# Layer 3 of a four-layer model: experts over 640 places each, rows moved by indirect transfers

## The diff under test

All 2,048 tokens are normalised, and transposed, in a block ahead of layer 3's loop; their routing is computed inside the first batch. In that batch 32 indirect transfers (16 tiles, two choices) scatter normalised rows to a buffer in device memory that has 640 places for each expert (320 for each choice). In batches 1 to 4 two experts a batch are computed, over their 640 places alone: load, transpose, up, down, bias, store. In batches 5 to 7 32 indirect transfers gather the rows back, and VectorE adds them with their weights. The loop is written out, the layer-1 weights' memory is released ahead of layer 3, and a block of another layer empties the places ahead of time.

```diff
+SLOTS3 = E3 * 2 * CAP3
 def layer3(...):
+                EXPERT_BATCHES = range(1, 1 + E3 // 2)
+                GATHER_BATCHES = range(1 + E3 // 2, B)
-                PIECES = [(e, c) for e in range(E3) for c in range(FC3 + T)]
-                SHARES = [1 if c < FC3 else FC3 // T for _, c in PIECES]
-                FIRST = 1
+                UPS = [(c, a) for c in range(FC3) for a in range(2)]
+                PIECES = [(k, what, n) for k in range(2) for what, count in (("turn", 1), ("up", len(UPS)), ("down", NX)) for n in range(count)]
+                SHARES = [1.6 if what == "down" else 1 for _, what, _ in PIECES]
+                FIRST = 3
+                LAST_PIECE = len(ORDER) - 4
...
+                A_LOGITS, A_SHIFT, A_EXP, A_RANK, A_PLACES, A_SLOTS = 1, 2, 3, 4, 7, 8
+                SCATTER_FROM = 14
...
 first(block), VectorE:
-                        norm_stats(dve, link, x[:, 0:T, :])
-                        norm_scale(dve, x[:, 0:T, :])
-                        route_logits(dve, link)
...
+                        for t in range(NT):
+                            link.tell(dve.bn_stats(st3[:, t, :], x[:, t, :]))
...
 steady(block, b):
+                  @block.sync
+                  def _(sp):
+                      if experts:
+                          if nth == 0:
+                              sp.wait_ge(s_scattered, 16 * 2 * NT)
+                          for k in range(2):
+                              o = expert(k) * 2 * CAP3
+                              sp.dma_start(xe[:, k], xbuf[o:o + 2 * CAP3, :]...).then_inc(s_xe[k], 16)
...
 VectorE:
-                        for e, c in piece_at.get(i - 2, []):
-                            if c == FC3 + T - 1:
-                                expert(e)
+                        if routing:
+                            if i == A_SHIFT:
+                                route_shift(dve, link)
+                            if i == A_RANK:
+                                route_rank(dve, link)
+                            if i == A_SLOTS:
+                                route_slots(dve, link)
+                        for k, what, n in pieces.get(i - 1, []):
+                            if what == "down" and n >= NX - 2:
+                                evacuate(k, n)
+                    for k, t in enumerate(gather):
+                        dve.wait_ge(s_gathered[k], 32 * (b - GATHER_BATCHES[0] + 1))
+                        link(dve.scalar_tensor_tensor(x[:, t, :], yg[:, k, 0, :], gain[:, 0, t:t + 1], x[:, t, :], ALU.mult, ALU.add))
+                        link(dve.scalar_tensor_tensor(x[:, t, :], yg[:, k, 1, :], gain[:, 1, t:t + 1], x[:, t, :], ALU.mult, ALU.add))
...
 GpSimd, after each key decay:
                         pool.tensor_tensor(k, k, two[...].broadcast_to([P, S // (2 * h), h]), ALU.mult).then_inc(sem("keyed"), 1)
+                        if routing and SCATTER_FROM <= i < SCATTER_FROM + 2 * NT:
...
+                            c, t = divmod(i - SCATTER_FROM, NT)
+                            pool.indirect_dma_start(xbuf[:, :], bass.IndirectOffsetOnAxis(ap=slot_to[:, c, t:t + 1], axis=0), xna[:, t, :], None,
+                                                    bounds_check=SLOTS3 - 1, oob_is_err=False).then_inc(s_scattered, 16)
+                        if i % 4 == 0 and i // 4 < 2 * len(gather):
...
+                            pool.indirect_dma_start(yg[:, k, c, :], None, ybuf[:, :], bass.IndirectOffsetOnAxis(ap=slot_from[:, c, gather[k]:gather[k] + 1], axis=0)).then_inc(s_gathered[k], 16)
...
 TensorE, piece(k, what, n):
-                            pe.matmul(psH[n % 2][:, 0:S], w13[:, e, c * P:(c + 1) * P], xnT[:], start=True, stop=True).then_inc(sem("hidden_ps"), 1)
...
+                            for c in range(NX):
+                                mm = pe.transpose(o, xe[:, k, c, :], ident[:])
...
+                            pe.matmul(psH[n % 2][:, 0:HALF], w13[:, e, c * P:(c + 1) * P], xeT[:, k, a * HALF:(a + 1) * HALF], start=True, stop=True).then_inc(sem("hidden_ps"), 1)
...
+                            for c4 in range(FC3):
+                                mm = pe.matmul(o, hm[:, c4, n * P:(n + 1) * P], w23[:, e, c4, :], start=c4 == 0, stop=c4 == FC3 - 1)
...
-                with nc.Fori(0, B) as b:
+                for b in range(B):
                     with nc.Block() as block:
-                        steady(block, x[:, bass.ds(b * T, T), :], x[:, bass.ds(b * T + T, T), :])
+                        steady(block, b)
```

More of the change, by code:

```diff
@@ L71, in constants @@
     out["level"] = level.reshape(P, -1)
+    c, e = np.arange(2)[:, None], np.arange(E3)[None, :]
+    out["base3"] = np.broadcast_to((e * 2 * CAP3 + c * CAP3 - 1).astype(np.float32).reshape(-1), (P, 2 * E3)).copy()
+    out["token3"] = (SLOTS3 + np.arange(B * T)[None, :] * P + i[:, None]).astype(np.float32)
     f = (np.float32(1.0) / np.float32(10000.0) ** (np.arange(0, ROPE, 2, dtype=np.float32) / np.float32(ROPE))).astype(np.float32)
@@ L196, in program, with sb1 @@
         sdown2 = sb("sdown2", [P, SP2, D])
-        carry = sb("carry", [P, 2, E3])
+        weights1 = ExitStack()
+        def sb1(name, shape):
+            return weights1.enter_context(nc.sbuf_tensor(name, shape, F32))
+        small1 = sb1("small1", [P, QL + KVL + 3])
+        wkr = sb1("wkr", [P, ROPE])
+        wdq = sb1("wdq", [QL, NH * P])
+        gq = sb1("gq", [P, 1])
+        wdv = sb1("wdv", [P, NH * VH])
+        wimp = sb1("wimp", [P, 1])
+        selk = sb1("selk", [P, NH * QK])
+        selv = sb1("selv", [P, NH * VH])
+        wink = sb1("wink", [P, NH * QK])
+        winv = sb1("winv", [P, NH * VH])
+        wpj = sb1("wpj", [P, 4, D])
+        win = sb1("win", [P, M1, J1])
+        f1 = sb1("f1", [P, 4, R1])
+        wo1 = sb1("wo1", [P, D])
+        wc1 = sb1("wc1", [P, R1, D])
+        b2o = sb1("b2o", [M1, 1])
+        b2b = sb1("b2b", [M1, P])
+        wout1 = sb1("wout1", [M1, D])
+        bias1 = sb1("bias1", [P, D])
         loads, loads12 = [], []
@@ L839, in layer3 @@
-                acc = lsb("acc", [P, T, D])
+                NT = B * T
+                xna = lsb("xna", [P, NT, D])
+                xnTa = lsb("xnTa", [P, NT * P])
+                st3 = lsb("st3", [P, NT, 6])
+                mv3 = lsb("mv3", [P, NT, 2])
+                ve3 = lsb("ve3", [P, NT])
+                rs3 = lsb("rs3", [P, NT])
+                mh3 = lsb("mh3", [P, NT])
+                r = {n: lsb("t_" + n, [P, NT, E3]) for n in ("l", "e", "p", "rank")}
+                oh = lsb("oh", [P, 2, NT, E3])
@@ new lines, in layer3 @@
+                kept = lsb("kept", [P, 2, NT, E3])
+                place = lsb("place", [P, 2, NT, E3])
+                tmx = lsb("tmx", [P, NT])
+                tsum = lsb("tsum", [P, NT])
+                keep = lsb("keep", [P, 2, NT])
+                slot = lsb("slot", [P, 2, NT])
+                away = lsb("away", [P, 2, NT])
+                gain = lsb("gain", [P, 2, NT])
+                slot_to = lsb("slot_to", [P, 2, NT], U32)
+                slot_from = lsb("slot_from", [P, 2, NT], U32)
@@ new lines, in layer3 @@
+                NX = 2 * CAP3 // P
+                xe = lsb("xe", [P, 2, NX, D])
+                xeT = lsb("xeT", [P, 2, NX * P])
+                hm = lsb("hm", [P, FC3, 2 * CAP3])
+                flat = hm[:].rearrange("p c n -> p (c n)")
+                gt, eq = (flat[:, n * NT * E3 * E3:(n + 1) * NT * E3 * E3].rearrange("p (t a b) -> p t a b", t=NT, a=E3) for n in range(2))
+                ye = lsb("ye", [P, 2, NX, D])
+                NG3 = 6
+                yg = lsb("yg", [P, NG3, 2, D])
@@ L840, in layer3 @@
                 v3 = lsb("v3", [P, T, NH3 * DK3])
+                s_xe = [lx.enter_context(nc.semaphore(f"slots_in{n}")) for n in range(2)]
+                s_ye = lx.enter_context(nc.semaphore("slots_out"))
+                s_scattered = lx.enter_context(nc.semaphore("scattered"))
+                s_gathered = [lx.enter_context(nc.semaphore(f"gathered{n}")) for n in range(NG3)]
                 edge = [lsb(f"edge{h}", [P, PAIRS, S // h]) for h in LEVELS + [P]]
@@ L907, in route_rank, with route_slots @@
                         dve.tensor_scalar(oh[:, c], r["rank"][:], float(c), None, ALU.is_equal).then_inc(sem("onehot"), 1)
-                def route_keep(dve, link):
+                def route_slots(dve, link):
+                    dve.wait_ge(sem("onehot"), 2)
                     dve.wait_ge(sem("places"), 1)
[L912 to L933, removed]
+                    places = psH[0][:, 0:2 * NT * E3].rearrange("p (c t e) -> p c t e", c=2, t=NT)
@@ new lines, in route_slots @@
+                    link.tell(dve.tensor_scalar(kept[:], places, float(CAP3), None, ALU.is_le))
+                    link(dve.tensor_tensor(place[:], places, base3[:].rearrange("p (c e) -> p c e", c=2).unsqueeze(2).broadcast_to([P, 2, NT, E3]), ALU.add))
+                    link(dve.tensor_tensor(kept[:], kept[:], oh[:], ALU.mult))
```

(154 more changed lines are left out.)

139 lines of the change are left out of this document (53 added, 86 removed).

## The program it belongs to

```python
xn = _layernorm(x, axis=-1)
x = x + _L3_attn_ref(xn, ...) + _L3_ffn_ref(xn, ...)

def _L3_attn_ref(x, W_q, W_k, W_v, W_gate, b_gate, W_o):   # H, dk, dv = 16, 64, 64
    a = jax.nn.sigmoid(x @ W_gate + b_gate).reshape(Bn, Tn, H, dk)
    def step(S, qkva):
        S = a_t[..., None] * S + k_t[..., None] * v_t[..., None, :]
        o_t = jnp.einsum('bhk,bhkv->bhv', q_t, S)
    ...
def _L3_ffn_ref(h, gate_w, gate_b, W1, b1, W2, b2):        # E, K, FF = 8, 2, 512
    CAP = math.ceil(1.25 * 4 * 256 * 2 / 8)                # 320
    probs = jax.nn.softmax(x @ gate_w.T + gate_b, axis=-1)
    topk_prob, topk_idx = jax.lax.top_k(probs, K)
    for c in range(K):
        idx, prb = topk_idx[:, c], topk_prob[:, c]
        oh = jax.nn.one_hot(idx, E)
        pos = take_along_axis(jnp.cumsum(oh, axis=0) - 1, idx)
        keep = pos < CAP
        buf_idx = jnp.where(keep, idx * CAP + pos, n_slots)
        xbuf = jnp.zeros((n_slots, Dm)).at[buf_idx].set(x, mode='drop')
        hmid = relu(einsum('ecd,edf->ecf', xbuf.reshape(E, CAP, Dm), W1) + b1)
        yb = einsum('ecf,efd->ecd', hmid, W2) + b2
        y = y + yb.reshape(n_slots, Dm)[clip(buf_idx)] * (prb * keep)[:, None]
    return y
```

## Where the time went without the edit

| what | us |
|---|---|
| time, median of 3 runs | 2083.13 (2082.84 to 2086.77) |
| the profiled execution's own time | 2084.03 |
| its span in the profile | 2082.2 |
| TensorE busy | 1811.7 (87%) |
| VectorE busy | 1400.8 (67%) |
| ScalarE busy | 809.0 (39%) |
| GpSimd busy | 709.0 (34%) |
| granted TensorE clock, mean of the span | 0.938 |

### Profiler output for the unedited kernel

One profiled execution on the slowest core, in us unless ns is written; L12 is line 12 of the kernel. 1 busy time (PEld: TensorE's weight loads), 2 busy tenths in 40 slices (PEclk: granted clock), 3 DMA queues, 4 the chain that ended last, 5 costly groups with the idle time before them and its releaser, 6 DMA issues. The chain is left out here.

```text
span 2082.2 us, 35325 instructions
## 1 busy us (share of the span) xinstructions
PE 1811.7 (87%) x12150; PEld 1445.3 (69%) x12150; DVE 1400.8 (67%) x3406; ACT 809.0 (39%) x2405; POOL 709.0 (34%) x919
## 2 busy tenths in 40 slices
PE   5766989898989898989688779898989899989997
PEld 4544767676767676767454458787878787878787
DVE  4545868686767776777566656676767676767676
ACT  1322646463646463646223223333333323333332
POOL 0013545453545453545322323222222222222222
PEclk9867999998999998999898879999999999999999
DMA  5000000000000000000210000000000000000000
GB/s 145 0 0 1 1 0 0 0 0 0 0 0 0 0 0 0 0 0 0 90 60 0 0 1 1 1 0 0 0 0 0 0 0 0 0 0 0 0 0 20
DMA packets 13500, 16.69 MB, mean 8 GB/s; under 512 B 5256, under 2 KB 11408, under 8 KB 13088
## 3 DMA queue, kind: packets, MB, share of 16 engines
q1 hardware_dynamic: 12512, 16.01, 2.4%
q10 hardware_dynamic: 960, 0.33, 0.1%
HBM read 15.29 MB, written 1.05 MB: 8 GB/s over the span
## 5 line engine op out<-in xcount | busy, mean ns | idle before, releaser
L1103 POOL TENSOR_TENSOR kk<-kk,edge 128x128 f32<-128x128 f32 x448 | 213.3, 477 | 630.3 <-PE bank L1209 621.8
L1050 DVE COPY_PREDICATED pT<-level,bank 128x256 f32<-128x256 uint32 x448 | 232.1, 518 | 158.6 <-PE bank L1209 154.2
L1736 ACT ACTIVATE sc<-bank,nmax 128x256 f32<-128x256 f32 (+1 forms) x512 | 209.6, 419 | 290.3 <-DVE nmax L1616 290.3
L1209 PE MATMUL bank<-qp,kk 128*128 128x128 f32 x1792 | 277.6, 283 | 23.3 <-DVE qp L1055 23.3
L1209 PEld LDWEIGHTS bank<-qp,kk 128*128 128x128 f32 x1792 | 244.0, 192 | 66.1 <-DVE qp L1055 46.5
L1534 POOL TENSOR_TENSOR sc<-sc,rr 128x512 f32<-128x512 f32 (+1 forms) x224 | 219.8, 983 | 165.4 <-DVE rr L1527 159.0
L1136 ACT ACTIVATE hm<-bank,b 128x256 f32<-128x256 f32 x256 | 121.1, 473 | 336.4 <-PE bank L1177 335.7
L1055 DVE TENSOR_TENSOR qp<-qp,edge 128x256 f32<-128x256 f32 x448 | 192.4, 429 | 0.0
L1616 DVE TENSOR_REDUCE nmax<-bank 128x2 f32<-128x512 f32 (+1 forms) x192 | 132.7, 691 | 45.5 <-PE bank L1819 39.5
L1177 PE MATMUL bank<-xnT,w 128*128 128x256 f32 x512 | 154.0, 383 | 0.0
L1401 POOL TENSOR_TENSOR k3T<-k3T,tk 64x512 f32<-64x512 f32 x66 | 83.1, 1259 | 182.3 <-DVE tk L1381 182.3
(11 more groups left out here) (340 smaller groups left out, 3719.3 us busy)
## 6 DMA issues: line engine op xcount, KB each, us to landing
w<-in_W SPq DMA_DIRECT2D x2, 2048.0 KB
wqkvg<-in_W_qkvg SPq DMA_DIRECT2D x1, 2048.0 KB
out_x<-x SPq DMA_DIRECT2D x1, 1024.0 KB, 5.1
level<-in_c_level SPq DMA_DIRECT2D x1, 896.0 KB
selk<-in_w_selk SPq DMA_DIRECT2D x1, 768.0 KB, 4.8
wink<-in_w_wink SPq DMA_DIRECT2D x1, 768.0 KB, 6.4
wdq<-in_w_dq SPq DMA_DIRECT2D x1, 576.0 KB, 5.4
up<-in_up2T SPq DMA_DIRECT2D x1, 512.0 KB, 4.0
```

Of the source, the lines that this page charges most:

```text
L1050: dve.copy_predicated(right, level[:, n - 1, :].rearrange("p (c h) -> p c h", h=h), ps[:, 0:S].rearrange("p (c h) -> p c h", h=h))
L1103: pool.tensor_tensor(k, k, two[:, :, 1:2].broadcast_to([P, S // (2 * h), h]), ALU.mult).then_inc(sem("keyed"), 1)
L1209: mm = pe.matmul(ps[:, t * P:(t + 1) * P], kk[:, s, t * P:(t + 1) * P], q, start=True, stop=True)
L1736: ins = act.activation(sc[:, i % RS, h * kn:(h + 1) * kn], ps[:, h * kn:(h + 1) * kn], ACT.Exp, bias=nmax[:, i % RS, h:h + 1], accum_out=r ...
```

## A guess before measuring

The prediction took TensorE to bound layer 3. Its terms, 125 + 4 x 92 + 3 x 86 + 8 = 759 us against 8 x 104 = 832, gave 73 us less, taken as 60: 2023 us, range 1980 to 2062.

## On the chip

Change in run time: -3.5%.

The changed kernel takes 2009.55 us (median of 4 runs, 2007.63 to 2019.23) against 2084.95 us for the kernel before: a ratio of 0.9646, 95% interval 0.9612 to 0.9681, about 75 us less. The profiled execution took 2007.63 us, its span is 2005.8 us.

What follows compares the result with a forecast made beforehand.

Steps and rivals of the forecast that it cites:

- TensorE bounds layer 3 in the kernel before: Layer 3, kernel before: TensorE is the limit, busy 75 to 77 of 80 us, VectorE 52 to 58.
- Expert work shrinks from 290 us on TensorE to about 104: Layer 3's experts on TensorE: up 48 us, down 42, transposes some 13, freeing about 185 us, 23 a batch.
- Batches without experts at 86 us: Batches 5 to 7 of layer 3: about 86 us each, set by VectorE's steps and the score, copy and decay chains.
- Batches 1 to 4 at 92 us: Layer 3's batches with experts: 92 us each, keeping some 26 us of TensorE work.
- First batch, 14 us of routing and 8 us of normalisation ahead: Layer 3's start: routing 16 tiles at once adds 14 us on VectorE's chain, normalising all tokens ahead adds 8.
- Scatters, 25 us: First batch: 32 scatters between key decays, 1.26 us each on GpSimd, make steps 1.74 us instead of 0.95, 25 us more.
- the batch figure may be 2 us high: Old batch of layer 3: the 104 us may be 2 us too high, so 60 us less was taken.
- The sum before that step, 73 us less: All eight batches of layer 3: 125 + 4 x 92 + 3 x 86 + 8 = 759 us against 832.
- The path to a slower end, a scatter of 5 us: First batch: key decays wait behind 5 us scatters, 145 us instead of 25, total about 2143; chance of slower overall 0.10.

## Review

### Why the direction and the size were right, and one cause was missed

The main cause of the 75 us: each of the seven batches after the first got shorter, by 96 us in all, because the change takes two things out of it, most of the expert rows and the normalisation and routing of the next batch. Against that, the first batch with the block ahead of it got 19.5 us longer.

| term, batches 1 to 7 | us | from |
|---|---|---|
| old batch to a batch without experts and routing, 7 x (106.0 - 86.1) | -139 | changed kernel without expert products |
| two experts a batch in four batches, 4 x 9.3 | +37 | 95.4 against 86.1 |
| gathers and their weighted additions in three batches | +6 | 88.3, 88.3, 87.4 against 86.1 |

The clock has a small part in the 139: batches of the kernel before took 104.9 us at a granted TensorE clock of 1.00 and 106.1 to 106.6 at 0.97 to 0.98, and five of its seven later batches had the lower clock. That is 1 us a batch of the mean, 106.0.

- **TensorE bounds layer 3 in the kernel before: held for the expert work.** TensorE is busy 97 to 100 us of a batch of 105 to 107. With the expert products left out of the kernel before, together with their work on ScalarE and VectorE, a batch fell from 106.0 to 94.0 us.
- **Expert work shrinks from 290 us on TensorE to about 104 (up 48, down 42, transposes 13): held.** The trace shows 44.9, 42.2 and 5.7.
- **Batches without experts at 86 us: the figure held (88.3, 88.3 and 87.4 with gathers, 86.1 without), the reason only in part.** The prediction read the fall from 104 us as TensorE set free of experts. Only 12.0 of some 20 us are that. Taking the normalisation and routing of the next batch out of every batch, experts kept, brought the kernel before from 2087.18 to 2039.15 us on the same chip and is worth 5.8 us a batch on its own. The prediction counted the routing only where it went, in the first batch, and never where it left. It mattered because the routing is a chain of small operations across VectorE, ScalarE and TensorE, during which the steps wait. Where no expert runs, the last couple takes 24.3 us with it and 17.1 without: TensorE waits 4.6 us there for decays of the queries on VectorE, and is busy 19.4 us instead of 16.4, at a granted clock of 0.93 for 1.00.
- **Batches 1 to 4 at 92 us: 3 us low.** They take 95.4; two experts cost 9.3 us over the batch without them, not 6.
- **First batch, 14 us of routing and 8 us of normalisation ahead: held as a sum.** From the end of layer 2 to the first couple's end (the first of its two last copies) the changed kernel takes 66.4 us, the kernel before without experts 45.8: 20.6 us more. Ranking 16 tiles takes five operations of 1.2 to 1.5 us; the comparison, eight times as wide, took 1.23 us and not eight times 545 ns. TensorE waits up to 6.9 us at once meanwhile (us in total, times, longest, in the first couple):

```profile
PE bank L1289 <- DVE qp L1123: 11.7, 5, 6.9
```

- **Scatters, 25 us: 17 to 19.** One holds GpSimd 1.08 us instead of the 1.26 assumed. With the scatters left out the kernel took some 18 us less by the ratios, and the second, third and last couple of the first batch were 7.9, 8.2 and 2.7 us shorter. The mechanism was as said: in the second and third couple TensorE waits 11.6 us for key decays that stand behind scatters. At a granted clock of 0.81 for 1.00, TensorE's own busy time in such a couple also rose from 16.75 to 20.09 us, which the prediction did not have.
- **The last step of the sum, "the batch figure may be 2 us high": wrong, and the step that made the 13 us of error.** 30 copies in 390 us gave 104 us; two ends of batches far apart give 106.0, so the figure was 2 us low.
- **The sum before that step, 73 us less where 75 were measured: closer than its terms, and partly luck.** It made the first batch with its block 125 + 8 - 104 = 29 us longer, where 19.5 were measured, and the seven others 102 us shorter, where 96 were. In those seven, old batches put 2 us too short offset most of new ones put 1 to 3 us too short.
- **The path to a slower end, a scatter of 5 us: did not happen.** No scatter took over 1.44 us.
- **The loop written out was not in the prediction.** Alone it brought the kernel before to a ratio of 0.9964 (0.9931 to 0.9998). Its batches took 104.8 us for 106.0, but between batches at a granted clock of 1.00 the loop shows only 0.45 us.

What stays open: how the 20.6 us of the first batch divide between the ranking on VectorE, the count products on TensorE (5.0 us) and the lower granted clock (0.85) there; no run separated them. Nor was the routing put back into the batches of the changed kernel: what it is worth comes from the kernel before.

### What to carry to other kernels

When a change moves a piece of work, price it at both ends: the place that it leaves may be a chain of small waits worth more than its busy time. Take a period from two equal events many periods apart, not from a count of them in a window. Compare periods at the same granted clock. A scatter or gather issued by an engine that also stands on the step's chain costs time where that engine becomes the last to release the step: 32 scatters, one a step, held GpSimd 34.6 us and cost 17 to 19, and 32 gathers, one in four steps, held it 37.5 us and cost 6 together with their weighted additions.

### What the runs showed of the hardware that was not expected

The two couples with most of the scatters ran at a granted TensorE clock of 0.81, while the same couples without scatters had 1.00; TensorE was busy 20.1 of 26.8 us there, with waits of up to 1.3 us between products. The first couple ran low with the scatters and without them, at 0.85 and 0.81. Batches of the kernel before took 104.9 us at 1.00 and 106.6 at 0.97, with the same work.

The eight loads and eight stores of 320 KB of expert rows, with a median landing time of 3.4 and 2.1 us, did not show in the batch time. At a granted clock of 0.98 a batch took 86.1 us with them, and 86.5 in the kernel before without experts and routing, which has no such transfers but still the loop.
